# Conditioned transformer block: the key-major half of attention in halves of the queries

**Profiler page.** How to read it: one execution, slowest core, us unless ns; L and a number is a source line. 1 busy time by engine, 2 the same in 40 slices (tenths; PEclk the granted TensorE clock), 3 DMA queues, 4 the chain that set the end, 5 groups by cost and what they waited for, 6 DMA issues and landing times.

```text
span 2324.4 us, 25988 instructions
## 1 busy us (share of the span) xinstructions
PE 2158.1 (93%) x8800; PEld 1270.9 (55%) x8800; DVE 1177.0 (51%) x1673; ACT 1419.8 (61%) x1997; POOL 569.1 (24%) x427
## 2 busy tenths in 40 slices
PE   7897888899999999989999999999999999998998
PEld 5443334347465565636556474655647465564777
DVE  3617174747254364826627263665726254374224
ACT  3567586867648384857738466676846658376111
POOL 0200100034130312145221121344312130334442
PEclk9888989999999999989999999999999999999999
DMA  8302202032130203135130301416021030403110
GB/s 268 102 11 60 51 28 70 6 98 93 56 91 20 68 24 88 64 95 158 50 86 25 83 26 33 120 43 199 24 71 39 25 85 19 109 24 114 37 54 36
DMA packets 56546, 160.02 MB, mean 69 GB/s; under 512 B 8432, under 2 KB 10992, under 8 KB 51584
## 3 DMA queue, kind: packets, MB, share of 16 engines
q1 hardware_dynamic: 56448, 158.75, 23.8%
HBM read 92.64 MB, written 14.70 MB: 46 GB/s over the span
## 4 chain that ended last, share of the span: by engine, by line
PE 69%; issue 11%; DVE 9%; ACT 8%; POOL 3%; DMA 1%; SPq 0%; ACTq 0%; DVEq 0%; POOLq 0%
PE tail L1136 12%; PE tail L1103 11%; PE tail L1280 10%; PE pair L1333 10%; PE pair L1166 8%; PE pair L1319 7%; DVE neg_max L1008 6%; PE pair L1103 4%; ACT probs L756 3%; ACT pair L747 3%; PE pair L1159 3%; PE tail L1129 2%; DVE attn_acc L924 1%; PE tail L1077 1%; POOL h_lo L546 1%
## 5 line engine op out<-in xcount | busy, mean ns | idle before, releaser
L1008 DVE TENSOR_REDUCE neg_max<-pair 128x1 f32<-128x1024 f32 x512 | 609.8, 1219 | 76.1 <-PE pair L1319 64.9
L747 ACT ACTIVATE pair<-pair,neg_max 128x1024 f32<-128x1024 f32 x512 | 557.4, 1089 | 121.6 <-DVE neg_max L1008 112.2
L756 ACT ACTIVATE probs<-pair 128x1024 f32<-128x1024 f32 x512 | 493.6, 1022 | 89.5 <-PE pair L1333 45.6
L1319 PE MATMUL pair<-k_st,q_st 97*128 97x512 f32 x1024 | 388.4, 464 | 73.4 <-ACT pair L747 47.4
L1333 PE MATMUL pair<-q_st,k_st 99*128 99x512 f32 x1024 | 338.1, 452 | 20.1 <-ACT probs L756 14.3
L1333 PEld LDWEIGHTS pair<-q_st,k_st 99*128 99x128 f32 x1024 | 182.4, 202 | 248.4 <-ACT probs L756 166.9
L1319 PEld LDWEIGHTS pair<-k_st,q_st 97*128 97x128 f32 x1024 | 190.2, 196 | 222.5 <-ACT pair L747 133.4
L1280 PE MATMUL tail<-probs,v_tok 128*32 128x512 f32 x2048 | 278.7, 623 | 0.6 <-ACT probs L756 0.6
L531 POOL TENSOR_TENSOR w_lo<-w_raw,w_hi 128x512 fp32r<-128x512 f32 x112 | 140.0, 1282 | 480.3 <-DVE fc_bias L906 418.5
L1166 PE MATMUL pair<-h,w_qkv 128*128 128x512 f32 x512 | 230.1, 602 | 8.1 <-issue 8.1
L539 POOL TENSOR_TENSOR u_lo<-u_full,u_hi 128x512 fp32r<-128x512 f32 x128 | 167.7, 1315 | 222.0 <-DVE u_hi L912 222.0
(11 more groups left out here) (125 smaller groups left out, 2564.8 us busy)
## 6 DMA issues: line engine op xcount, KB each, us to landing
w_raw<-in_wfc SPq DMA_DIRECT2D x16, 1026.0 KB, 5.2
q_st<-q_hi SPq DMA_DIRECT2D x128, 128.0 KB, 2.4
k_st<-k_hi SPq DMA_DIRECT2D x128, 128.0 KB, 2.4
w_raw<-in_wfc SPq DMA_DIRECT2D x16, 1024.0 KB, 4.8
w_qkv<-in_wqkv SPq DMA_DIRECT2D x17, 769.5 KB, 4.3
x_next<-in_x SPq DMA_DIRECT2D x4, 2048.0 KB, 8.6
attn_acc<-in_x SPq DMA_DIRECT2D x4, 2048.0 KB, 9.8
mlp_acc<-in_fc_b SPq DMA_DIRECT2D x4, 2048.0 KB, 16.9
```

Source lines behind the costliest of these rows:

```text
L747: nc.scalar.activation(dst[:, :], dst[:, :], ACT.Exp, bias=neg_max[:, t:t + 1], accum_out=den[:, t:t + 1]).then_inc(exp_done, 1)
L756: nc.scalar.activation(probs[:, (kt % 2) * HG + h, :], place(units, "key", j)[:, :], ACT.Exp).then_inc(exp_done, 1)
L1008: nc.vector.tensor_reduce(neg_max[:, t:t + 1], place(units, "score", t)[:, :], AX_X, ALU.max, negate=True).then_inc(neg_max_ready, 1)
L1319: last = nc.tensor.matmul(dst[:, half * N:(half + 1) * N], q_st[0:MAX_ROW, h, qt * P:(qt + 1) * P], k_st[0:MAX_ROW, h, half * N:(half + 1) ...
```

**Old kernel.**

| | before |
|---|---|
| time, median of 3 runs | 2329.59 us (2322.93 to 2329.64) |
| time of the profiled execution | 2326.19 us |
| its span | 2324.4 us |
| TensorE matmuls busy | 2158.1 us (93%) |
| VectorE busy | 1177.0 us (51%) |
| ScalarE busy | 1419.8 us (61%) |
| GpSimd busy | 569.1 us (24%) |
| chain that ended last | TensorE 69%, issue 11%, VectorE 9%, ScalarE 8% |
| mean granted TensorE clock | 0.961 |

**Task.**

```python
def _modulate(x, shift, scale):
    return x * (1.0 + scale[:, None, :]) + shift[:, None, :]
def _attention(x, padding_mask, qkv_w, qkv_b, proj_w, proj_b):
    qkv = x @ qkv_w.T + qkv_b
    qkv = qkv.reshape(b, n, 3, H, HD).transpose(2, 0, 3, 1, 4)
    q, k, v = (qkv[0], qkv[1], qkv[2])
    attn = jnp.einsum('bhnd,bhmd->bhnm', q, k) * HD ** (-0.5)
    mask = padding_mask[:, None, :] & padding_mask[:, :, None]
    attn = jnp.where(mask[:, None, :, :], attn, -1000000000.0)
    attn = jax.nn.softmax(attn, axis=-1)
    out = jnp.einsum('bhnm,bhmd->bhnd', attn, v)
    return out.transpose(0, 2, 1, 3).reshape(b, n, cdim) @ proj_w.T + proj_b
mod = jax.nn.silu(c) @ ada_w.T + ada_b
shift_msa, scale_msa, gate_msa, shift_mlp, scale_mlp, gate_mlp = jnp.split(mod, 6, axis=1)
h = _modulate(_layernorm(x), shift_msa, scale_msa)
x = x + gate_msa[:, None, :] * _attention(h, padding_mask, qkv_w, qkv_b, proj_w, proj_b)
h = _modulate(_layernorm(x), shift_mlp, scale_mlp)
h = jax.nn.gelu(h @ fc1_w.T + fc1_b, approximate=True) @ fc2_w.T + fc2_b
x = x + gate_mlp[:, None, :] * h
```

**Modification.** The key-major stretch now runs over halves of the queries. A unit is one key tile with two heads by 512 queries, in place of one head by 1024 queries; all key tiles of the first half of the queries come before those of the second. A group of value products needs two units, `probs` has four places of one group each, and group g stands after the unit pair g + 2. The layout of `q_st`, of the rows of maxima and of the rows of denominators follows the halves, and the query stretch takes the tiles of the first half of the queries of all heads first. The first turn stands after score unit 18 in place of 26, the third turn ahead of key unit 5 in place of 6. The denominators go out in two transfers. What is left out of the diff only follows the new layout (mask rows, names, the views of the second weights in `q_st`).

```diff
--- before
+++ after
@@ -49,13 +49,14 @@
 Q_EARLY_AFTER = 30
 FC2_HIGH_AT = 2
 V_FIRST = 8
-EARLY = HG - 1
-EARLY_TILES = EARLY * TT
-TURN0_AFTER = 26
+HALF_TILES = TILES // HALVES
+GROUPS = HALVES * TT
+SLOTS = 4
+LAG = 2
+TURN0_AFTER = 18
 TURN1_AT = 2
-TURN2_AT = 6
+TURN2_AT = 5
 SPREAD_AT = 12
-KEY_ORDER = [(0, 0), (0, 1), (0, 2), (1, 0), (1, 1), (0, 3), (1, 2), (1, 3)] + [(kt, h) for kt in range(2, TT) for h in range(HG)]
 
 LAST_STORES = ((0, 4), (4, 6), (6, 7), (7, 8))
 
@@ -110,17 +111,19 @@
     return units
 
 
+def score_of(t):
+
+    return t % HALF_TILES // (TT // HALVES), t // HALF_TILES * (TT // HALVES) + t % (TT // HALVES)
+
+
+def key_of(j):
+
+    return j // HALF_TILES, j % HALF_TILES // 2, j % 2
+
+
 def weighed_after(j):
 
-    kt, h = KEY_ORDER[j]
-    if kt >= 2:
-        return {0: (0, 1) if kt == 2 else None, 1: (kt - 1, 0), 3: (kt - 1, 1)}.get(h)
-    return (0, 0) if j == HG * 2 - 1 else None
-
-
-def keys_through(kt):
-
-    return 1 + max(j for j, (k, h) in enumerate(KEY_ORDER) if k == kt)
+    return j // 2 - LAG if j % 2 and j // 2 >= LAG else None
 
 
 def block_kernel(nc, x, cond_t, mask, wqkv, wproj, wfc1, wfc2, proj_b, fc2_b, ada_wt, ada_bt, ada_bg, out):
@@ -149,7 +152,7 @@
 
         h1 = sb("h1", [P, KT, S])
 
-        q_st = sb("q_st", [P, HG, S], F32R)
+        q_st = sb("q_st", [P, HALVES, HG, N], F32R)
         k_st = sb("k_st", [P, HG, S], F32R)
         v_tok = sb("v_tok", [P, TT, P])
         attn_ch = sb("attn_ch", [P, S])
@@ -195,7 +198,7 @@
 
         big = in_turn(
             [("u_hi", [P, JT, S], F32R), ("u_lo", [P, JT, S], F32R)],
-            [("probs", [P, 2 * HG, S], F32)],
+            [("probs", [P, SLOTS, HG, N], F32)],
             [("qf", [P, S], F32), ("kf", [P, S], F32), ("q_hi", [P, S], F32R), ("q_lo", [P, S], F32R),
              ("k_hi", [P, S], F32R), ("k_lo", [P, S], F32R)],
         )
...
@@ -330,7 +333,7 @@
             return pair[units.index((what, i)) % 3]
 
         late_row = P // 2
-        turns = ((max_cols, max_rows, slice(0, 2 * EARLY_TILES)), (max_cols, max_rows, slice(late_row, late_row + 2 * (TILES - EARLY_TILES))),
+        turns = ((max_cols, max_rows, slice(0, 2 * HALF_TILES)), (max_cols, max_rows, slice(late_row, late_row + 2 * HALF_TILES)),
                  (den_cols, den_rows, slice(0, 2 * TILES)))
 
         def at(dram, i):
@@ -385,8 +388,12 @@
 
             def stack_rows(src, st, part, h):
 
-                sp.dma_start(st[part * HD:(part + 1) * HD, h, :].bitcast(F32),
-                             src[h * HD:(h + 1) * HD, :].bitcast(F32)).then_inc(stack_loaded[h], 16)
+                rows = src[h * HD:(h + 1) * HD, :].bitcast(F32)
+                if st.shape[1] == HALVES:
+                    dst, rows = st[part * HD:(part + 1) * HD, :, h, :], rows.rearrange("p (s q) -> p s q", q=N)
+                else:
+                    dst = st[part * HD:(part + 1) * HD, h, :]
+                sp.dma_start(dst.bitcast(F32), rows).then_inc(stack_loaded[h], 16)
 
             def stack_q(n):
 
@@ -464,13 +471,14 @@
                     sp.wait_ge(norm_t[0], TT)
                     sp.dma_start(x_next[:, :, :], row_block(x, 1)).then_inc(x_loaded, 16)
 
-                for late, heads in ((0, slice(0, EARLY)), (1, slice(EARLY, HG))):
+                for late in range(HALVES):
                     sp.wait_ge(stat_t_ready, 3 * n + late + 1)
-                    sp.dma_start(q_st[MAX_ROW:MAX_ROW + 2, heads, :].bitcast(F32).rearrange("r h (t j) -> r (h t) j", j=P),
+                    sp.dma_start(q_st[MAX_ROW:MAX_ROW + 2, late, :, :].bitcast(F32).rearrange("r h (t j) -> r (h t) j", j=P),
                                  max_rows[turns[late][2], :]).then_inc(rows_loaded[late], 16)
                 sp.wait_ge(stat_t_ready, 3 * n + 3)
-                sp.dma_start(den_row[:, :].bitcast(F32).rearrange("h (t j) -> h t j", j=P),
-                             den_rows[:, :]).then_inc(den_loaded, 16)
+                for half in range(HALVES):
+                    sp.dma_start(den_row[:, half * N:(half + 1) * N].bitcast(F32).rearrange("h (t j) -> h t j", j=P),
+                                 den_rows[half * TILES:(half + 1) * TILES, :]).then_inc(den_loaded, 16)
                 if m is None and not known(n, 0):
                     load_wproj(n, g)
                 if ln2 is not None and not last_batch:
...
@@ -749,11 +760,13 @@
                 if m is not None:
                     act.wait_ge(fc2_full, TT * (m + 1))
 
-                for j, (kt, h) in enumerate(KEY_ORDER):
+                for j in range(TILES):
+                    group, heads = j // 2, j % 2
                     act.wait_ge(score_t_full, TILES * n + j + 1)
-                    if kt >= 2 and h == 0:
-                        act.wait_ge(probs_used, HALVES * (TT * n + kt - 1))
-                    nc.scalar.activation(probs[:, (kt % 2) * HG + h, :], place(units, "key", j)[:, :], ACT.Exp).then_inc(exp_done, 1)
+                    if group >= SLOTS and heads == 0:
+                        act.wait_ge(probs_used, GROUPS * n + group - SLOTS + 1)
+                    nc.scalar.activation(probs[:, group % SLOTS, 2 * heads:2 * heads + 2, :],
+                                         place(units, "key", j)[:, :].rearrange("p (h q) -> p h q", h=2), ACT.Exp).then_inc(exp_done, 1)
 
             loops(act, step)
 
@@ -994,6 +1007,12 @@
                     dve.wait_ge(stat_turned, 3 * n + i + 1)
                     nc.vector.tensor_copy(rows[which, :], place(units, "turn", i)[which, 0:P]).then_inc(stat_t_ready, 1)
 
+                def divide(half):
+
+                    cols = slice(half * N, (half + 1) * N)
+                    dve.wait_ge(probs_used, GROUPS * n + TT * (half + 1))
+                    nc.vector.tensor_tensor(attn_ch[:, cols], tail[:, cols], den_bc[:, cols], ALU.mult).then_inc(attn_ready, 1)
+
                 def filled(t):
 
                     for what, tt in due.get(t, ()):
@@ -1007,21 +1026,22 @@
                     dve.wait_ge(score_full, TILES * n + t + 1)
                     nc.vector.tensor_reduce(neg_max[:, t:t + 1], place(units, "score", t)[:, :], AX_X, ALU.max,
                                             negate=True).then_inc(neg_max_ready, 1)
-                    if t == EARLY_TILES - 1:
-                        max_split(0, 0, EARLY_TILES)
+                    if t == HALF_TILES - 1:
+                        max_split(0, 0, HALF_TILES)
                     if t == TURN0_AFTER + 1:
                         turned_out(0)
-                max_split(1, EARLY_TILES, TILES)
+                max_split(1, HALF_TILES, TILES)
                 turned_out(1)
                 filled(TILES)
 
                 dve.wait_ge(exp_done, 2 * TILES * n + TILES)
                 nc.vector.reciprocal(inv_den[:, :], den[:, :]).then_inc(stat_step, 1)
                 dve.wait_ge(stat_step, 4 * n + 3)
-                nc.vector.tensor_copy(den_cols[:, 0:TILES].bitcast(F32R), inv_den[:, :]).then_inc(stat_step, 1)
+                by_half = inv_den[:, :].rearrange("p (s t) -> p s t", s=HALVES)
+                parts = den_cols[:, 0:2 * TILES].rearrange("p (s r t) -> p s r t", s=HALVES, r=2)
+                nc.vector.tensor_copy(parts[:, :, 0, :].bitcast(F32R), by_half).then_inc(stat_step, 1)
                 dve.wait_ge(stat_step, 4 * n + 4)
-                nc.vector.tensor_tensor(den_cols[:, TILES:2 * TILES], inv_den[:, :], den_cols[:, 0:TILES],
-                                        ALU.subtract).then_inc(stat_ready, 1)
+                nc.vector.tensor_tensor(parts[:, :, 1, :], by_half, parts[:, :, 0, :], ALU.subtract).then_inc(stat_ready, 1)
                 turned_out(2)
                 scale_q_weights(n + 1)
                 dve.wait_ge(den_spread, n + 1)
@@ -1032,10 +1052,8 @@
                     fc1_high(0)
 
                 dve.wait_ge(den_bc_ready, n + 1)
-                for half in range(HALVES):
-                    cols = slice(half * N, (half + 1) * N)
-                    dve.wait_ge(probs_used, HALVES * TT * n + HALVES * (TT - 1) + half + 1)
-                    nc.vector.tensor_tensor(attn_ch[:, cols], tail[:, cols], den_bc[:, cols], ALU.mult).then_inc(attn_ready, 1)
+                divide(0)
+                divide(1)
 
             loops(dve, step)
 
@@ -1268,18 +1286,18 @@
                         pe.wait_ge(proj_added, TT * n)
                 units = query_units() + key_units()
 
-                def weigh(kt, half):
-
-                    if half == 0:
-                        if kt == 0:
-                            if m is not None:
-                                pe.wait_ge(fc2_added, TT * (m + 1))
-                            pe.wait_ge(v_ch_ready, HALVES * (n + 2) if more else HALVES * (n + 1))
-                        pe.wait_ge(exp_done, 2 * TILES * n + TILES + keys_through(kt))
+                def weigh(group):
+
+                    half, kt = group // TT, group % TT
+                    if group == 0:
```

(46 more changed lines are left out.)

**Predicted.** The prediction took TensorE as the bound in the steady part, 2.12 us per pair, and counted only the earlier value products: 16 x about 1.1 us = 18 us off 2329.6 us, giving 2312 us, range 2288 to 2330 us.

**After the run.** Slower: a run takes 0.52% more time than it did.

The kernel with the change takes 2338.67 us (median of 5 runs, 2333.85 to 2342.88), beside 2324.26 us of the kernel before in the same comparison. The ratio is 1.0052, with a 95% interval of 1.0032 to 1.0073: slower by half a per cent.

What follows compares the result with a forecast made beforehand.

Steps and rivals of the forecast that it cites:

- The earlier turn of the maxima is off the path, zero.: Query stretch: the earlier turn of the maxima, like the new query tile order, was off the path and counted zero.
- The first value products start about 2 us sooner, which fills an idle gap.: Start of each key-major stretch: value products stand behind the sixth key unit, not the eighth, filling an idle gap.
- At half clock 2 us hold 1 us of work: Start of each key-major stretch: 2 us hold about 1 us of full-speed work, so 1.0 to 1.5 us per step.
- the way to the other side: Key-major stretch: earlier value products starve ScalarE, or 3 us more half speed costs 1.5 us per step; 2350 us; slower 0.11.
- the steady part is unchanged: Steady part of the key-major stretch: matmuls stay the same, 1.12 us keys plus 1.00 us value products per pair.
- the exponential keeps its 1.02 us: Key-major stretch, ScalarE: each of the 32 exponentials takes 1.02 us.
- the 38.0 us that ScalarE waited for a place of probabilities: Key-major stretches: this wait, 38.0 us over 16 steps, goes with four places but hardly pays, since TensorE is the bound.

**Why the prediction was wrong.**

The forecast was 2312 us, 18 us less than before, from value products that start 2 us sooner in each of 16 stretches; measured were 2338.67 us, 0.52% more than before.

**The main cause is the place of two small transposes in the order of TensorE's work, not the new order of the attention itself.** The transposes are the turns, which make rows of the queries' maxima and of the denominators. The change also moved the turn of the first maxima from behind score unit 26 to behind 18, and the turn of the denominators (the third turn) from ahead of key unit 6 to ahead of 5. With the first put back, and all else of the change kept, the kernel took 2325.45 us; with the second put back as well 2309.14 us, a ratio of 0.9921 to the kernel before (0.9896 to 0.9947). So the change without these two moves is 0.8% faster than the kernel before. The first of them costs about 13 us, and the second about 16 us with the first put back; the second was not put back alone.

**"The earlier turn of the maxima is off the path, zero."** This step failed, and it decided the sign. A turn holds one of three PSUM places, so the score units beside it come later. The forecast gave no reason for the zero but that the turn is off the path, and did not look at what stands around it in TensorE's queue. In the program, score units 18 and 19 of steps 0 to 3 carry no piece of other work, while 26 has a piece of values and, in steps 1 to 3, 27 one of the projection. Around the early turn of step 2 TensorE was idle for 1.41, 0.73 and 0.94 us in a row, the granted clock fell to half for 6.8 us, and the query stretches of steps 1 to 3 took 140.3 us in place of 133.0. With the turn put back only an idle time of 0.73 us was left there, and they took 134.0 us. From step 4 on every score unit has a piece of other work behind it, and there the same early turn cost nothing in steps 5, 6, 9, 10, 13 and 14: their query stretches took 45.7 us each before and with the change. That points to the missing pieces of work as the reason why the early place is worse, but it was not tried by itself, and other steps moved by up to 1.3 us either way.

**"The first value products start about 2 us sooner, which fills an idle gap."** The start was nearly right: 5.3 us behind the first exponential in place of 6.9 on average. The gap was hardly there. The stretch from 1139.5 to 1142.7 us, quoted in the forecast for its half clock, shows TensorE busy 3.14 of 3.20 us in the same line, and of the 1.03 us that TensorE was idle in the whole of that key-major stretch, 0.92 us lay within 2 us of its first exponential, long before any value products can stand. Value products put there push key units back, and the sum of work stays. With the value products three key tiles behind in place of two, so that they start 1.8 us later than with the change, the kernel took 2340.33 us, only 1.7 us more and within the spread of the runs. What the stretches without half clock gain, 35.2 to 34.4 us, does not come from the lag: at three tiles such a step takes 83.3 us to the start of the next and at two 83.2 us, beside 84.1 us before (35.2 + 48.9). Of these 0.9 us only 0.4 us is idle time of TensorE, 2.0 us before and 1.6 us after; which part of the change brings the gain was not taken apart.

**"At half clock 2 us hold 1 us of work", with the clock taken as given.** The forecast let the same half clock stand after the change, and named its growth only as the way to the other side (where its own figures, 16 x 1.5 us over 2330 us, give 2354 and not 2350 us). It was the term to work out. Half clock in the key-major stretches grew from 81 to 97 us, in 14 of 16 stretches in place of 10. When extra matmuls that repeat a result kept TensorE busy at the start of these stretches, it fell to 21 us, and the changed kernel took 2312.16 us, 26.5 us less, with 144 more matmul instructions in the page's count. With the first turn put back as well it took 2301.89 us, beside 2317.29 us for the kernel before with the same kind of filling (two more extra matmuls per step). The gain of the new order, some 15 us, is there once the clock is held; without the filling, and with the third turn at its new place, all of it was lost (2325.45 us).

The Trainium skill, page "TensorE: Matmul & The Clock Gate", section "A second HAM failure mode: psum-queue depth-cycling", tells of a bf16 kernel in which short idle times between groups of matmuls, as PSUM places are used in turn, let the clock swing between half and full. The traces here agree: idle times of 0.73 to 1.41 us stand around the first turn where the clock falls, and the clock record holds only 1.00 and 0.50.

**The third turn**, that of the denominators. The forecast passed over it. Ahead of unit 5 it stands before the sixth key unit and the first value products, and TensorE is idle for 0.52 us behind it where the clock is full. Ahead of unit 6 that idle time is gone, the first value products start 4.5 us behind the first exponential in place of 5.2, and half clock falls from 96 to 75 us. The start and the clock moved together, so this run doesn't part them. Two stretches that are both without half clock differ by only 0.3 us, 34.4 and 34.1 us, or 5 us over 16 steps, so the loss of 16 us needs the clock as well. Its amount is not all of it either: with 6.8 us of half clock, a stretch from step 4 on takes 36.3 to 36.5 us in place of 36.9 to 37.5.

**Right** were: the steady part is unchanged (1.12 us per four key matmuls and 0.99 us per group of value products), the exponential keeps its 1.02 us, and the 38.0 us that ScalarE waited for a place of probabilities went away. That it hardly pays fits the trace, where ScalarE's whole idle time before these exponentials stayed at 90.1 us (89.5 us before), but the four places were not tried by themselves.

**Open**: what exactly decides whether a stretch falls to half clock. With the first turn put back, ten runs spread from 2321.95 to 2331.93 us with a mean granted clock of 0.962 to 0.954, so where the fall comes differs from run to run as well.

**What to carry to other kernels.**

When units of work share a few PSUM places in turn, a tiny transpose that waits for another engine can cost the place and the gap, not only its 0.3 us; put it where TensorE has other work on both sides, and try each such place by itself, apart from the reordering that it came with. Before counting an earlier start as a gain, read TensorE's busy time in the very stretch it moves into: at half clock it may be fully busy. Where a stretch begins with TensorE waiting on another engine, the granted clock behind it is part of the sum, and cheap repeated matmuls that overwrite the same result show in one run what holding the clock would be worth.

**What the runs showed of the hardware that was not expected.**

Extra matmuls made the kernel faster: 9 more per step at the start of the key-major stretches, and 26.5 us less; 11 more per step in the kernel before, and 10.4 us less. And the clock fell where TensorE had only short idle times, the longest of the three around the first turn of step 2 being 1.41 us, and stayed low after the engine was busy again: in the changed kernel's step 8 the clock stood at 0.50 from 1146.9 to 1150.3 us, with TensorE busy 3.35 us of 3.40, and at 0.52 on to 1153.5 us, with TensorE busy throughout.
